# Four 128-column matmuls for one of 512 columns, and new slot tables, in a four-layer attention and expert kernel

## The chip, the cores and the metric

The kernel runs on one core of a Trainium2 chip. The metric is device time in microseconds (us), the median of several runs. Engines are named as in the profile: PE is TensorE (matmuls), PEld its weight loads, DVE VectorE, ACT ScalarE, POOL GpSimd, SP the SyncE queue that issues most DMAs.

## The reference

```python
x  = layernorm(L0_attn_x)                       # (2, 1024, 128) f32, no weights
out = L0_attn_x + transformer(x) + experts(x)

def transformer(x):                             # L=4 layers, D=128, H=16 heads of 8, F=512
    for i in range(4):
        xn = layer_norm(x, ln1_w[i], ln1_b[i])
        q, k, v = split(xn @ in_proj_w[i].T + in_proj_b[i])
        s = einsum('bhqd,bhkd->bhqk', q, k) / sqrt(8) + causal_alibi_mask
        x = x + softmax(s) @ v @ out_proj_w[i].T + out_proj_b[i]
        xn = layer_norm(x, ln2_w[i], ln2_b[i])
        x = x + gelu(xn @ ffn1_w[i].T + ffn1_b[i]) @ ffn2_w[i].T + ffn2_b[i]
    return layer_norm(x, final_w, final_b)

def experts(x):                                 # 8 experts, each row goes to its best two
    for e in range(8):
        acc += gate[e] * (gelu(x @ w1[e] + b1[e]) @ w2[e] + b2[e])
```

## The kernel before

**Phases, units, slots.** Attention of one layer for one of the two sequences ("row") is a phase; four layers and two rows make eight: "first", then "odd" and "even" three times in turn, then "last". A phase has four units of four heads. A unit has 24 slots, one for each pair of second-pass matmuls, and each slot has two halves. Slots are counted through a phase, 0 to 95, and halves 0 to 191. While a phase computes attention for one row, the projections, feed-forward layers and layer norms of the other row run between its slots. These pieces are called contents.

**The two passes.** In each unit PE makes the scores of the unit transposed (`p2_pair`, L1024, with mask matmuls L1030), ACT takes their exponentials (L830), and PE multiplies them with the values (`p2_values`, L1042). The row maximum that the exponential needs is found one unit ahead: PE makes the scores of the next unit (`p1_step`, L1005 and mask L1011, 40 steps to a unit) and DVE takes the maximum of each (`maximum`, L1296). The steps share two PSUM banks, 5 and 6 (in a few units also 7), so PE may write step k only when DVE is through with step k-2.

**Contents.** All contents of a phase share PSUM bank 7; each waits until the one before it has been taken out of the bank. `turn` brings the negated maxima of half a unit into rows (L916), ACT copies them (L799), and SP sends them into the operand `Qop` with four DMAs (L482). `wo` is the output projection (L975), taken out by DVE (L1243). `ln1` and `ln2` are the transposes behind a layer norm (L924), taken out by ACT (L790). `q`, `k` (L985) and `v` (L989) are projections, taken out by DVE. `h` is the first feed-forward layer, of the transformer (L944, chunks 0 and 1) or of an expert (L948, chunks 2 and 3), taken out by ACT (L803) or DVE (L1220); ACT's gelu (L812) follows, and `y` is the second layer (L961, L964) in four parts.

**The normalisation chain.** A unit's softmax sums go to DRAM. At a place in the order, DVE takes the reciprocal of them (`reciprocals`, L1273); SP writes it out (L505) and reads it back spread over the heads (L511, tile names `x<-orec`); DVE multiplies the attention result with it (`normalise`, L1278, tile names `x<-x`); only then may `wo` run.

**What sets the order.** Nothing is scheduled at run time. The dictionary `PLANS` holds, for each kind of phase, `pace` (how many first-pass steps stand in each half, one string of 48 digits for each unit), `contents` (slots of PE's pieces, and as the last number the half in which DVE, or the slot = half // 2 in which ACT, takes the piece out), and the slots of the gelus, of the layer-norm statistics (`stats1`, `stats2`), of the reciprocals (`recip`), of the normalisations (`norm`: the first number for this row's first half of the columns, the second for the other row's second half) and of the splits into bf16 parts (`hi`, `mid`). PE, DVE and ACT each walk through the same table in their own `phase` function and wait for each other by semaphores. In a half, DVE does the maxima first, then takes contents out, then does layer-norm and normalisation steps. SP and POOL have a fixed order written out in code.

**The lines that change.** An f32 matmul is shown in the trace as two records, each with its weight load. `h_piece` for chunks 0 and 1 and `project` for q and k issue one matmul of 512 columns; all other f32 pieces are already four matmuls of 128 columns.

## Time and profile before

| | |
|---|---|
| median of 3 runs | 1409.22 us (1408.23 to 1413.84) |
| profiled execution, its own time | 1407.19 us |
| its span, first to last instruction | 1405.4 us |
| busy share of the span | PE 85%, DVE 70%, ACT 62%, POOL 27%, PEld 43% |
| mean granted clock of PE | 0.95 |

Busy shares are averages over the span. A matmul's busy time holds the part of its latency that the next matmul overlaps, so a PE that is busy is not a PE at its peak; the distance from the start of one piece to the start of the next instruction tells more. In the timeline a row is a run of like instructions: start, length, engine, line, tiles, count, and in brackets the idle time of the engine before it with what ended it. The phases start at 78.3, 229.0, 392.9, 552.4, 720.9, 880.4, 1045.6 and 1203.9 us (first, odd, even, odd, even, odd, even, last).

### The profile page before, as it was taken

How to read it: one execution, taken by the hardware profiler on the slowest of the kernel's cores; microseconds unless marked ns; L12 is line 12 of the kernel's file. 1: busy time of each engine (PE TensorE's matmuls, PEld its weight loads, DVE VectorE, ACT ScalarE, POOL GpSimd, SP SyncE). 2: the span in 40 equal slices, each digit the busy share in tenths (PEclk: the TensorE clock that was granted, in tenths of full speed). 3: DMA queues.
4: the chain of work that ended last, by engine and by line, in shares of the span. 5: the costliest groups of instructions: out<-in, count | busy, mean ns of one | idle time of the engine just before them, and what ended most of it. 6: DMA issues, size and time to landing. Idle time of an engine off the chain costs nothing.

```text
span 1405.4 us, 29401 instructions
## 1 busy us (share of the span) xinstructions
PE 1201.6 (85%) x11804; PEld 600.9 (43%) x11804; DVE 983.4 (70%) x2114; ACT 867.5 (62%) x1115; POOL 378.3 (27%) x567
## 2 busy tenths in 40 slices
PE   3687898899888998889988899899988899888864
PEld 2333344445544444444544445444444444443323
DVE  5887677677776777667776677768777677656633
ACT  2055566767666666577567675676666676565742
POOL 3153712322131300322222220423203210133641
PEclk9589899999999999899999999999999999999978
DMA  8210532313240232304333131403423040211110
GB/s 256 87 49 22 183 102 84 110 64 120 82 143 26 84 98 68 111 27 130 108 93 93 64 115 35 148 19 123 122 68 102 21 160 29 67 49 40 48 54 16
DMA packets 108872, 120.14 MB, mean 85 GB/s; under 512 B 12096, under 2 KB 95168, under 8 KB 108736
## 3 DMA queue, kind: packets, MB, share of 16 engines
q1 hardware_dynamic: 100288, 90.38, 20.7%
q0 software_dynamic: 8448, 27.88, 6.5%
q8 instruction: 94, 1.54, 0.4%
q14 instruction: 42, 0.34, 0.1%
HBM read 78.63 MB, written 40.89 MB: 85 GB/s over the span
## 4 chain that ended last, share of the span: by engine, by line
PE 55%; DVE 25%; ACT 9%; issue 5%; DMA 4%; SPq 2%; POOL 1%; POOLq 0%; DVEq 0%; ACTq 0%
DVE mx L1296 17%; PE PS L1042 14%; PE PS L1005 11%; PE PS L1024 7%; ACT PR L830 4%; PE PS L961 4%; PE PS L944 3%; PE PS L964 3%; PE PS L948 2%; PE PS L985 2%; PE PS L1011 2%; DVE st L1186 2%; PE PS L924 1%; ACT hb L812 1%; PE PS L1030 1%
## 5 line engine op out<-in xcount | busy, mean ns | idle before, releaser
L1296 DVE TENSOR_REDUCE mx<-PS 128x1 f32<-128x512 f32 (+3 forms) x1280 | 753.6, 632 | 261.3 <-PE PS L1011 173.1
L830 ACT ACTIVATE PR<-PS 128x1024 f32<-128x1024 f32 (+3 forms) x768 | 596.0, 808 | 320.4 <-PE PS L1030 209.2
L1005 PE MATMUL PS<-Kop,Qop 64*128 64x512 bf16 (+3 forms) x1536 | 386.7, 339 | 102.5 <-DVE mx L1296 95.3
L1042 PE MATMUL PS<-PR,vbuf 128*32 128x512 f32 (+3 forms) x3072 | 336.8, 508 | 1.3 <-ACT PR L830 1.3
L1024 PE MATMUL PS<-Qop,Kop 64*128 64x512 bf16 (+3 forms) x1536 | 313.9, 334 | 16.0 <-ACT PR L830 10.4
L1005 PEld LDWEIGHTS PS<-Kop,Qop 64*128 64x128 bf16 x1536 | 107.4, 95 | 338.4 <-DVE mx L1296 257.6
L1024 PEld LDWEIGHTS PS<-Qop,Kop 64*128 64x128 bf16 x1536 | 97.3, 94 | 161.1 <-issue 74.3
L1011 PE MATMUL PS<-idb,mk 64*128 64x64 bf16 (+1 forms) x1536 | 164.3, 203 | 0.0
L1030 PE MATMUL PS<-idb,mk 64*128 64x64 bf16 x2048 | 147.8, 192 | 0.0
L1011 PEld LDWEIGHTS PS<-idb,mk 64*128 64x128 bf16 x1536 | 126.9, 97 | 45.5 <-issue 4.6
L631 POOL CAST mp<-negm 128x16 bf16<-128x16 f32 x64 | 16.5, 258 | 482.3 <-DVE negm L1303 482.2
L1030 PEld LDWEIGHTS PS<-idb,mk 64*128 64x128 bf16 x2048 | 120.1, 96 | 28.3 <-issue 2.6
L602 POOL TENSOR_TENSOR rstd<-ve,mhalf 128x4 f32<-128x4 f32 x40 | 42.0, 1050 | 225.1 <-DVE ve L1197 224.9
L1042 PEld LDWEIGHTS PS<-PR,vbuf 128*32 128x32 f32 x3072 | 63.5, 109 | 64.9 <-issue 38.3
L944 PE MATMUL PS<-xnT,wF 128*128 128x512 f32 x128 | 73.8, 669 | 7.7 <-ACT hb L803 5.2
L961 PE MATMUL PS<-wF,hb 128*128 128x128 f32 x512 | 72.4, 292 | 7.2 <-ACT hb L812 5.9
L803 ACT ACTIVATE hb<-PS,wF 128x512 f32<-128x512 f32 x64 | 44.0, 688 | 50.3 <-PE PS L944 50.0
L961 PEld LDWEIGHTS PS<-wF,hb 128*128 128x128 f32 x512 | 63.7, 199 | 17.5 <-ACT hb L812 9.5
L607 POOL TENSOR_TENSOR x<-x,parts 128x1024 f32<-128x1024 f32 x16 | 34.2, 2137 | 111.0 <-ACT parts L817 111.0
L799 ACT ACTIVATE mrow<-PS 12x512 bf16<-12x512 bf16 x64 | 37.0, 578 | 35.2 <-PE PS L916 34.8
L620 POOL TENSOR_TENSOR xr<-xr,wR 128x512 f32<-128x512 f32 x28 | 35.5, 1269 | 68.9 <-DVE xc L1209 68.9
L812 ACT ACTIVATE hb<-hb 128x2048 f32<-128x2048 f32 x26 | 49.7, 1910 | 0.3
(104 smaller groups left out, 1111.1 us busy)
## 6 DMA issues: line engine op xcount, KB each, us to landing
Qop<-qst SPq DMA_DIRECT2D x64, 256.0 KB, 2.7
Kop<-kst SPq DMA_DIRECT2D x64, 256.0 KB, 3.2
kst<-parts SPq DMA_DIRECT2D x32, 256.0 KB, 2.9
qst<-parts SPq DMA_DIRECT2D x16, 384.0 KB, 2.5
kst<-parts SPq DMA_DIRECT2D x32, 128.0 KB, 2.4
qst<-parts SPq DMA_DIRECT2D x16, 256.0 KB, 2.7
Qop<-mrow SPq DMA_DIRECT2D x256, 3.0 KB
onum<-osb SPq DMA_DIRECT2D x256, 16.0 KB
```

The source lines that it names most:

```text
L803: act.activation(hb[:, HBUF[k], f, :], PS[:, bank, :], ACT.Identity, bias=wF[:, 2 * F + f:2 * F + f + 1])\
L812: act.activation(hb[:, HBUF[chunk], :, :], hb[:, HBUF[chunk], :, :], ACT.Gelu).then_inc(S["s_gelu"], 1)
L830: act.activation(PR[:, c % 4, :, 0:n], PS[:, 2 * (c % 2):2 * (c % 2) + 2, 0:n], ACT.Exp)\
L944: last = pe.matmul(PS[:, bank, :], wF[:, P * f:P * f + P], xnT[:, row, 512 * c:512 * c + 512], start=True, stop=True)
L961: last = pe.matmul(PS[:, bank, P * j:P * j + P], hb[:, HBUF[k], m, P * j:P * j + P], wF[:, F + P * m:F + P * m + P], start=(m == 0), stop= ...
L964: last = pe.matmul(PS[:, bank, P * j:P * j + P], hb[:, HBUF[k], j, P * m:P * m + P], w2G[:, j, P * m:P * m + P], start=(m == 0), stop=(m = ...
L1005: last = pe.matmul(PS[:, bank, n * e:n * e + n], Qop[r, par, a, P * i:P * i + P], Kop[r, kb, a, 512 * c:512 * c + n], start=e == 0, stop=n ...
L1011: last = pe.matmul(heads_of_bank[:, :, at:at + ROWS], mk1[r, side, :], idb[r, r].unsqueeze(1).to_broadcast([ROWS, len(heads), ROWS]), star ...
L1024: last = pe.matmul(PS[:, 2 * (c % 2) + j, 0:n], Kop[r, kb, a, P * kt:P * kt + P], Qop[r, par, a, q0:q0 + n], start=True, stop=not DIAG[t])
L1030: last = pe.matmul(PS[:, 2 * (c % 2) + j, ROWS * side:ROWS * side + ROWS], mk2[r, side, :], idb[r, r], start=False, stop=side == 1)
L1042: last = pe.matmul(PS[32 * h:32 * h + 32, 4, q0 - 512 * qh:512], vbuf[:, par, kt, h, :], PR[:, 2 * (t % 2) + h // 2, h % 2, 0:n], start=t ...
L1296: dve.tensor_reduce(mx[:, par, i, 2 * heads[0] + j:2 * heads[-1] + j + 1:2, c], PS[:, bank, 0:n * len(heads)].rearrange("p (h n) -> p h n" ...
```

## The change

Two things. In `h_piece` (chunks 0 and 1) and in `project` (q and k) the one matmul of 512 columns becomes four of 128 columns with the same weights, into the same bank. And all four tables of `PLANS` are new: the same contents in the same order, with other slots, other halves in which they are taken out, and another distribution of the 40 first-pass steps of each unit. SP's and POOL's order is the same. Some rows of the tables, and the code:

```diff
 "first":
-            ((2,), 'turn0', 1, 2), ((13,), 'turn0', 0, 26), ...
+            ((2,), 'turn0', 1, 3), ((19,), 'turn0', 0, 38), ...
-            ... ((40,), 'ln1', 1, 80), ((40,), 'q', 1, 78), ((40,), 'k', 1, 80), ...
+            ... ((40,), 'ln1', 1, 78), ((40,), 'q', 1, 78), ((43,), 'k', 1, 85), ...
 "odd":
-        pace=("200001021210000202212101100102202010101002302011",
+        pace=("301100002000120021101120022012100101101300211111",
-            ((13,), 'wo', 1, 24), ((14, 15, 16, 17), 'y', 0, 39), ...
+            ((13,), 'wo', 1, 27), ((14, 16, 16, 17), 'y', 0, 40), ...
-        recip=(89, 8), norm=(95, 10), hi=(30, 46), mid=(33, 55), final=(55, 79)),
+        recip=(89, 7), norm=(95, 12), hi=(29, 47), mid=(34, 55), final=(58, 85)),
 "even":
-            ((1,), 'wo', 0, 3), ((1,), 'turn0', 1, 5), ...
+            ((0,), 'wo', 0, 1), ((1,), 'turn0', 1, 7), ...
-            ((23,), 'h', (1, 3), 46), ... ((60,), 'turn2', 0, 121), ...
+            ((25,), 'h', (1, 3), 51), ... ((65,), 'turn2', 0, 131), ...
-        recip=(90, 5), norm=(94, 11), hi=(32, 43), mid=(33, 49), final=(78, 79)),
+        recip=(88, 5), norm=(94, 12), hi=(29, 43), mid=(33, 49), final=(83, 84)),
 "last":
-              "000112210021010122120021000204002001102110001012",
+              "000013041010000402001031002321000101200100113100",
@@ h_piece
-                    last = pe.matmul(PS[:, bank, :], wF[:, P * f:P * f + P], xnT[:, row, 512 * c:512 * c + 512],
-                                     start=True, stop=True)
+                    for m in range(4):
+                        at = 512 * c + P * m
+                        last = pe.matmul(PS[:, bank, P * m:P * m + P], wF[:, P * f:P * f + P], xnT[:, row, at:at + P],
+                                         start=True, stop=True)
@@ project
-                    last = pe.matmul(PS[:, bank, :], wA[:, D * s:D * s + D], xnT[:, row, 512 * c:512 * c + 512],
-                                     start=True, stop=True)
+                    for m in range(4):
+                        at = 512 * c + P * m
+                        last = pe.matmul(PS[:, bank, P * m:P * m + P], wA[:, D * s:D * s + D], xnT[:, row, at:at + P],
+                                         start=True, stop=True)
```

Lines of the new kernel stand up to four lower than those of the kernel before; the order below prints each kernel with its own numbers.

The first place is DVE's order in the first unit of the first odd phase, from the reciprocal to the output projection of the second half. `x32<-x32` is the normalisation, `xr<-PS,xr` takes `wo` out, `mx<-PS` are maxima. Before:

```order
L1273 RECIPROCAL den<-den 64x128
L1296 TENSOR_REDUCE mx<-PS 128x1 x3
L1296 TENSOR_REDUCE mx<-PS 128x2 x2
L1296 TENSOR_REDUCE mx<-PS 128x1
L1278 TENSOR_TENSOR x32<-x32 128x512
L1296 TENSOR_REDUCE mx<-PS 128x1 x2
L1243 TENSOR_TENSOR xr<-PS,xr 128x512
```

The same place in DVE's order of the changed kernel:

```order
L1277 RECIPROCAL den<-den 64x128
L1300 TENSOR_REDUCE mx<-PS 128x1 x2
L1307 TENSOR_REDUCE negm<-mx 128x16
L1300 TENSOR_REDUCE mx<-PS 128x1 x4
L1300 TENSOR_REDUCE mx<-PS 128x2 x2
L1300 TENSOR_REDUCE mx<-PS 128x1 x2
L1282 TENSOR_TENSOR x32<-x32 128x512
L1300 TENSOR_REDUCE mx<-PS 128x1 x2
L1247 TENSOR_TENSOR xr<-PS,xr 128x512
```

Ten maxima and a small reduction stand between the reciprocal and the normalisation, where six maxima stood.

The second place is PE's order at the start of the first even phase: `wB,x32` is `wo` of the first half, `idb,mp` the `turn` behind it in the same bank, `PR,vbuf` the values. Before:

```order
L1042 MATMUL PS<-PR,vbuf 32x512 x4
L1005 MATMUL PS<-Kop,Qop 128x256 x2
L1011 MATMUL PS<-idb,mk1 128x2x64 x2
L1024 MATMUL PS<-Qop,Kop 128x512 x2
L1030 MATMUL PS<-idb,mk2 128x64 x4
L1005 MATMUL PS<-Kop,Qop 128x384
L1011 MATMUL PS<-idb,mk1 128x64 x2
L975 MATMUL PS<-wB,x32 128x128 x4
L916 MATMUL PS<-idb,mp 12x128 x4
```

The same place in PE's order of the changed kernel:

```order
L977 MATMUL PS<-wB,x32 128x128 x4
L1046 MATMUL PS<-PR,vbuf 32x512 x4
L1009 MATMUL PS<-Kop,Qop 128x128 x2
L1015 MATMUL PS<-idb,mk1 128x2x64 x2
L1028 MATMUL PS<-Qop,Kop 128x512 x2
L1034 MATMUL PS<-idb,mk2 128x64 x4
L1009 MATMUL PS<-Kop,Qop 128x256 x2
L1015 MATMUL PS<-idb,mk1 128x2x64 x2
L1009 MATMUL PS<-Kop,Qop 128x256 x2
L1015 MATMUL PS<-idb,mk1 128x2x64 x2
L916 MATMUL PS<-idb,mp 12x128 x4
```

`wo` has moved ahead of the values, and a pair of the second pass and several first-pass steps now stand between it and the `turn`.

The third place is PE's order in slots 8 and 9 of the first odd phase, where an `h` piece (`xnT,wF`) stands. Before:

```order
L1005 MATMUL PS<-Kop,Qop 128x512
L944 MATMUL PS<-xnT,wF 128x512
L1042 MATMUL PS<-PR,vbuf 32x128 x4
L1005 MATMUL PS<-Kop,Qop 128x128 x2
L1011 MATMUL PS<-idb,mk1 128x2x64 x2
```

In the changed kernel:

```order
L946 MATMUL PS<-xnT,wF 128x128 x4
L1046 MATMUL PS<-PR,vbuf 32x128 x4
L1009 MATMUL PS<-Kop,Qop 128x512
L1028 MATMUL PS<-Qop,Kop 128x384 x2
L1034 MATMUL PS<-idb,mk2 128x64 x4
```

The piece is now four instructions, and other first-pass steps stand around it.

## Rows read from the trace of the kernel before

**Rows 1.** The page: busy time of the engines; the chain that ended last.

```profile
PE 1201.6 (85%) x11804; PEld 600.9 (43%) x11804; DVE 983.4 (70%) x2114; ACT 867.5 (62%) x1115; POOL 378.3 (27%) x567
...
PE 55%; DVE 25%; ACT 9%; issue 5%; DMA 4%; SPq 2%; POOL 1%; POOLq 0%; DVEq 0%; ACTq 0%
```

**Rows 2.** The page's costliest groups: count, busy us, mean ns, idle before, releaser.

```profile
L1296 DVE TENSOR_REDUCE mx<-PS 128x1 f32<-128x512 f32 (+3 forms) x1280 | 753.6, 632 | 261.3 <-PE PS L1011 173.1
```

**Rows 3.** Waits in total: who for whom, us, times, longest us.

```profile
PE PS L1005 <- DVE mx L1296: 95.3, 217, 2.3
```

**Rows 4.** Groups by form on PE, columns as above.

```profile
L944 PE MATMUL PS<-xnT,wF 128*128 128x512 f32 x128 | 73.8, 669 | 7.7 <-ACT hb L803 5.2 <-ACT xnT L790 2.5
...
L985 PE MATMUL PS<-xnT,wA 128*128 128x512 f32 x64 | 39.4, 710 | 6.9 <-ACT xnT L790 4.2 <-DVE x L1248 2.5
```

**Rows 5.** Groups by form of PE's weight loads.

```profile
L961 PEld LDWEIGHTS PS<-wF,hb 128*128 128x128 f32 x512 | 63.7, 199 | 17.5 <-ACT hb L812 9.5 <-issue 7.0
```

**Rows 6.** Timeline of PE in the first odd phase, slots 10 to 15.

```profile
246.71 1.13 PE L944 MATMUL PS<-xnT,wF 128*128 128x512 f32 x2
247.77 0.34 PE L1024 MATMUL PS<-Qop,Kop 64*128 64x384 bf16 x2
...
252.80 0.39 PE L1005 MATMUL PS<-Kop,Qop 64*128 64x512 bf16 x1 [1.61 <-DVE mx L1296]
...
256.85 0.39 PE L1005 MATMUL PS<-Kop,Qop 64*128 64x256 bf16 x2 [0.91 <-DVE mx L1296]
...
257.40 1.16 PE L961 MATMUL PS<-wF,hb 128*128 128x128 f32 x8
258.49 0.39 PE L1005 MATMUL PS<-Kop,Qop 64*128 64x512 bf16 x2
```

**Rows 7.** Timeline of DVE, same stretch.

```profile
242.21 0.93 DVE L1273 RECIPROCAL den<-den 64x128 f32<-64x128 f32 x1
...
251.45 0.69 DVE L1278 TENSOR_TENSOR x<-x 128x512 f32<-128x512 f32 x1 [3.94 <-DMA x<-orec]
...
255.50 0.69 DVE L1243 TENSOR_TENSOR xr<-PS,xr 128x512 f32<-128x512 f32 x1 [2.17 <-PE PS L975]
```

**Rows 8.** Timeline of SP's queue, same stretch.

```profile
246.12 0.60 SPq L511 DMA_DIRECT2D x<-orec  x1
```

**Rows 9.** Timeline of PE, the same place in the second odd phase.

```profile
576.22 0.39 PE L1005 MATMUL PS<-Kop,Qop 64*128 64x512 bf16 x1 [1.42 <-DVE mx L1296]
...
581.01 0.60 PE L1005 MATMUL PS<-Kop,Qop 64*128 64x256 bf16 x2 [0.49 <-DVE mx L1296]
```

**Rows 10.** Timeline of PE, the same place in the third odd phase.

```profile
903.78 0.39 PE L1005 MATMUL PS<-Kop,Qop 64*128 64x512 bf16 x1 [0.92 <-DVE mx L1296]
...
907.86 0.39 PE L1005 MATMUL PS<-Kop,Qop 64*128 64x256 bf16 x2 [0.91 <-DVE mx L1296]
```

**Rows 11.** Windows, first units of odd phases one, two: busy us, PEclk, DMA share, GB/s.

```profile
229.00:275.80 46.80, 41.17 (x386) 19.66 (x381) 32.38 (x82) 30.08 (x40) 15.75 (x23) 1.00 0.30 94
552.40:603.00 50.60, 45.43 (x384) 22.38 (x379) 32.79 (x83) 30.52 (x41) 16.31 (x23) 0.90 0.31 95
```

**Rows 12.** Timeline of PE at the start of the first even phase, slot 1.

```profile
395.82 1.16 PE L975 MATMUL PS<-wB,x 128*128 128x128 f32 x8
397.93 0.38 PE L916 MATMUL PS<-idb,mp 128*12 128x128 bf16 x4 [0.94 <-DVE xr L1243]
```

**Rows 13.** Timeline of DVE just before it.

```profile
392.62 0.68 DVE L1278 TENSOR_TENSOR x<-x 128x512 f32<-128x512 f32 x1
```

**Rows 14.** Timeline of PE, first even phase, slots 22 and 23.

```profile
434.54 1.12 PE L944 MATMUL PS<-xnT,wF 128*128 128x512 f32 x2 [0.61 <-ACT hb L803]
```

**Rows 15.** Timeline of PE, first phase, slot 40, at half clock.

```profile
143.71 2.08 PE L985 MATMUL PS<-xnT,wA 128*128 128x512 f32 x2 [0.84 <-DVE x L1248]
```

**Rows 16.** Timeline of SP's queue in the third unit of the first even phase.

```profile
501.50 0.39 SPq L462 DMA_DIRECT2D Qop<-qst  x1
```

**Rows 17.** Timeline of PE, first step of the fourth unit, slot 72.

```profile
511.56 0.23 PE L1005 MATMUL PS<-Kop,Qop 64*128 64x128 bf16 x1
```

More of the change, by code:

```diff
@@ L74 @@
     "first": dict(
-        pace=("001201110303020030010040101010000103110014020200",
-              "001022011300021021030200021011100200001240002020",
-              "103100010021011011120111111200112110012100120210",
-              "101020101113011100111002100130040010201211001003"),
+        pace=("110111021101022110010050010001102110020016001001",
+              "022001020200211102020011202002100110020042012000",
+              "102002100012000021101111300214010100003210112100",
+              "000320011003101000311021000130030300121011010003"),
@@ L79 @@
         contents=(
[6 rows of a table removed]
-        gelu=(11, 19, 52, 85), stats2=(5, 18), stats1=(20, 35),
-        recip=(88, 3), norm=(93, 13), hi=(30, 48), mid=(35, 52), final=(72, 75)),
[6 rows of a table added]
+        gelu=(6, 18, 51, 86), stats2=(7, 24), stats1=(21, 35),
+        recip=(88, 4), norm=(95, 16), hi=(29, 51), mid=(34, 54), final=(71, 75)),
     "odd": dict(
-        pace=("200001021210000202212101100102202010101002302011",
-              "111100222002000201001111030210001120112011202001",
-              "110021021101200002002002020402011101101101012102",
-              "220102022000200000201113022000010022110102101021"),
+        pace=("301100002000120021101120022012100101101300211111",
+              "121200102111020002100110201110011012022111021010",
+              "012011110110020102002111021301102000022001011202",
+              "220100121101200100102002201202000140200020210011"),
@@ L93 @@
         contents=(
[12 rows of a table removed]
-        gelu=(13, 29, 61, 87), stats2=(2, 14), stats1=(21, 34),
-        recip=(89, 8), norm=(95, 10), hi=(30, 46), mid=(33, 55), final=(55, 79)),
[12 rows of a table added]
+        gelu=(13, 27, 60, 87), stats2=(2, 14), stats1=(20, 35),
+        recip=(89, 7), norm=(95, 12), hi=(29, 47), mid=(34, 55), final=(58, 85)),
     "even": dict(
-        pace=("211110200020012120011200110201101212000200202020",
-              "200002510021001120020010002202001100121102110021",
-              "000012112112200020010300020020012001111111101221",
-              "101210001020020011010102030521021011011100301100"),
+        pace=("011220011100020202102002020110102220001120002111",
+              "200120221102000210200200001410000011112101111012",
+              "010002211112030001030002021001010101211110201301",
+              "011101200020020010102002123402102100102020012000"),
@@ L113 @@
         contents=(
[10 rows of a table removed]
-        gelu=(13, 29, 61, 83), stats2=(1, 16), stats1=(20, 36),
-        recip=(90, 5), norm=(94, 11), hi=(32, 43), mid=(33, 49), final=(78, 79)),
[10 rows of a table added]
+        gelu=(13, 29, 59, 84), stats2=(0, 14), stats1=(19, 36),
+        recip=(88, 5), norm=(94, 12), hi=(29, 43), mid=(33, 49), final=(83, 84)),
     "last": dict(
-        pace=("040010011002011211202001102030001000021121020103",
-              "000112210021010122120021000204002001102110001012",
-              "001200011222110030010040000020004001030211001031",
+        pace=("130001111001110300201120101021110100050100011121",
+              "000013041010000402001031002321000101200100113100",
+              "000002212031101012010021110100100140001402002011",
@@ L130 @@
               "000000000000000000000000000000000000000000000000"),
         contents=(
[6 rows of a table removed]
-        gelu=(13, 25, 67, 84), stats2=(0, 15), stats1=(20, 35),
-        recip=(90, 4), norm=(95, 10), hi=(32, 48), mid=(35, 48), final=(80, 95)),
[6 rows of a table added]
+        gelu=(13, 25, 67, 81), stats2=(1, 15), stats1=(20, 35),
+        recip=(91, 5), norm=(92, 10), hi=(33, 47), mid=(35, 50), final=(80, 95)),
 }
```

68 rows, old and new, of the table contents are left out of this document.

## The prediction

> **What bounds the kernel now.** I read the page's busy times and its chain first: PE is busy 85% of the span, and of the chain that ends last 55% is PE's and 25% DVE's [rows 1]. So this is a PE-bound kernel that is held up by DVE. Where, the list of waits tells: PE waited 217 times for the maxima of the first pass, 95.3 us together [rows 3], and one maximum takes DVE 0.632 us [rows 2]. Two banks stand between them, so whatever stops DVE stops PE two steps later. The timeline shows which stops they are, and that is where I look for the new tables' worth. The mean over all slots hides it: the phases are nearly alike and the same few places come back three times.
>
> **The split into four.** Two records make one f32 matmul. There are 128 records of the feed-forward piece and 64 of the projections [rows 4], so 64 + 32 = 96 pieces change. A piece of 512 columns holds PE from 246.71 to 247.77, 1.06 us until the next instruction starts; a piece of four times 128 columns (the second feed-forward layer, same shape of work) from 257.40 to 258.49, 1.09 us [rows 6]. That is 0.03 us more for each, 96 x 0.03 = **+2.9 us**. The bounds are 0, if all of it falls where PE would wait anyway, and +2.9, as all other f32 pieces already run in this form. Nothing speaks for a gain: the result comes out later as well (1.16 against 1.13 us, [rows 6]). At half clock one 512 piece takes 2.08 us [rows 15], about twice the length, so I take the same difference there.
>
> One rule speaks against this part. The new form loads the same weights four times: eight loads for a piece where two stood. The rows show a load of 0.199 us [rows 5], and eight of them, 1.59 us, are longer than the whole 1.09 us of such a piece [rows 6]; so the loads must overlap each other's matmuls. The Trainium skill, page "TensorE: Matmul & The Clock Gate", Part 3 on row and column tiling, has weight loads overlap with matmuls in flight only where the row group differs, and these all use the full array; its section on LDWEIGHTS gives a load of 128 columns as 107 ns, by which six more loads would add an estimated 96 x 6 x 0.107 = 62 us. This case's rows are against the first of these, and I go by the rows.
>
> **The normalisation in the odd phases.** DVE ends the reciprocal at 242.21 + 0.93 = 243.14. The second transfer is issued at 246.12 [rows 8], and DVE, which has reached the normalisation after six maxima, stands still for 3.94 us until 251.45 [rows 7]: the chain from reciprocal to data takes 8.3 us. Then two maxima, and DVE stands 2.17 us more for `wo` [rows 7]. PE pays with 1.61 and 0.91 us [rows 6], in the second odd phase with 1.42 and 0.49 [rows 9], in the third with 0.92 and 0.91 [rows 10]: 2.52 + 1.91 + 1.83 = 6.3 us. The new table takes the reciprocal in slot 7 and the normalisation in slot 12 instead of 8 and 10. Five slots of this unit, 46.8 us [rows 11] over 24 = 1.95 us each, are 9.8 us against 8.3 + 0.93. The order shows ten maxima between the two, 6.3 us of DVE's own work, so some of the 8.3 us is covered by PE's `h` pieces and not by DVE; I expect a rest of the wait of 0 to 2 us that PE hardly feels. `wo` out is moved from half 24 to 27, behind more maxima, so the second stop shrinks as well. So up to **-6.3 us** go. What is late next is the gelu in slot 13, which the table leaves there.
>
> In the second odd phase PE's granted clock is 0.90 in this unit against 1.00 in the first, and the unit takes 50.6 against 46.8 us [rows 11]; the low stretch begins right behind the stop. If the stop goes, up to 3.8 us go with it; but such drops come at several places and need not stay away. I take half, **-1.9 us**, ends 0 and -3.8.
>
> **The start of the even phases.** `wo` and the `turn` behind it stand in one slot; both use bank 7, and PE stands 0.94 us until DVE has taken `wo` out [rows 12]. Now `wo` is one slot earlier with a pair and first-pass steps in between. Three phases: **-2.8 us**. The cost could be that `wo` now waits for the normalisation at the end of the phase before, and the values behind it on PE with it. That ends at 392.62 + 0.68 = 393.30 [rows 13], 0.4 us behind the start of slot 0, where PE does a pair of the second pass first; I cost it at nothing, at most 0.4 us three times.
>
> **Smaller places.** Of two `h` pieces in even slot 23 the second moves to slot 25; a piece there waits 0.61 us for ACT [rows 14], three times, **-1.8 us**. In the first phase `ln1`, `q` and `k` no longer stand in one slot; `k` waited 0.84 us for DVE there [rows 15], **-0.8 us**.
>
> **Late turns.** Two turns go late: even slot 60 to 65, first phase 13 to 19. SP works in order, and behind a turn's four DMAs stand the loads for the unit after next and the outputs. Before, the load is issued at 501.50 [rows 16] and its first reader on PE starts at 511.56 [rows 17], 10.1 us. Five mean slots, (552.4 - 392.9) / 96 = 1.66 us each, are 8.3 us, and the slowest transfer at hand (246.12 to 251.45) takes 5.3 us [rows 7, 8]: 8.3 + 5.3 - 10.1 = 3.5 us over. But the third even unit has no contents but its turns, so its slots are shorter than the mean, and most transfers are shorter. I cost it at nothing, at most 3.5 us in each even phase and once in the first phase.
>
> **The rest of the tables.** All pace strings are new. Counting the digits over 2 in the strings (steps for which PE has no free bank), weighted by the phases, gives 73 before and 77 now: 4 x 0.632 = 2.5 us if all of it shows, less in the odd phases, more in "last", whose second unit has 8 where it had 2. I take 0, with an end at a tenth of the other waits, 0.1 x (95.3 - 6.3) = 8.9 us, on both sides.
>
> **The sum.** Waits that go: 6.3 + 2.8 + 1.8 + 0.8 = 11.7 us. A removed wait is kept only as far as the next engine is ready. DVE is busy 32.38 of 46.80 us in the odd unit [rows 11], so it has room, but PE's other waits on it stay; between all and nothing I take three quarters, -8.8 us. With the clock -1.9 and the split +2.9 that is -7.8 us. The profiled execution would go from 1407.19 to 1399.4 us. It lies 2.0 us under the median of the runs, 1409.22, and the predicted median is **1401.4 us**.
>
> **Rivals.** *The waits come back:* DVE has the same number of maxima, and what PE doesn't wait for in slot 13 it waits for in slot 16. For it speaks that PE's waits are many and short (95.3 us in 217, [rows 3]); against it the room that DVE has. With a quarter kept, no gain of clock and the split paid: -2.9 + 2.9 = 0, 1409.2 us. *Late loads:* if the turns in even slot 65 and in the first phase's slot 19 bring the loads 3.5 us late, four times 3.5 = 14.0 us come on top of a gain that does not hold: 1409.2 + 14 = 1423 us, or 1415.4 with the forecast's gain. It decides from two of these places on; for it speaks SP's strict order, against it that the places stand in the unit with the shortest slots. *A better table:* all of the 11.7 us, all 3.8 of the clock, and a tenth of the other waits, 8.9: 1409.2 + 2.9 - 24.4 = 1387.7 us. *Loads in line:* if the repeated loads of one weight tile don't overlap, six more of 0.199 us on each of 96 pieces are 115 us, 1524 us; the second layer's pieces [rows 6] speak against it. *The order does nothing:* if the transfer is later by as much as the normalisation, the odd stop stays; that falls together with the first rival.
>
> **How the numbers follow.** About 0.5%, 7 us, is what a measurement of this kernel can tell from no change, so faster is below 1402.2 and slower above 1416.3. I give the forecast 0.42 (from 1395 to 1405, three quarters of it below 1402.2), the better table 0.16, the waits that come back 0.20, the late loads or a worse crowding 0.20, the loads in line 0.02. Faster: 0.32 + 0.16 = 0.48. Within: 0.10 + 0.20 = 0.30. Slower: 0.22. Eight in ten: from 1388, the better table, to 1418, in the late loads.
>
> **What would show it.** In the profile of the changed kernel: the wait of the normalisation for `x<-orec` gone from the three odd phases, and PE's waits in their slots 13 and 14 with it; the turn of even slot 1 without a wait; the split pieces at 1.09 us to the next start; the total of PE's waits for maxima some 6 to 10 us below 95.3. Wrong it would be with that total above 100 us, with waits of PE for `Kop<-kst` at the start of units, or with the split pieces above 1.2 us.

## The result

| | before | changed |
|---|---|---|
| median of 4 runs each | 1409.02 us | 1387.06 us (1385.87 to 1390.52) |
| profiled execution, its span | 1407.19, 1405.4 us | 1385.87, 1384.1 us |
| mean granted clock, profiled execution | 0.950 | 0.958 |

The ratio is 0.9841, 95% interval 0.9813 to 0.9869: 22 us faster. The prediction said faster by 7.8 us, 1401.4, with a range from 1388 to 1418. The sign came true, the size did not.

The page of the changed kernel, lines that answer to [rows 1, 2], and the row of the split `h` pieces:

```profile
PE 1195.6 (86%) x12380; PEld 664.2 (48%) x12380; DVE 986.9 (71%) x2114; ACT 869.7 (63%) x1115; POOL 378.5 (27%) x567
...
PE 59%; DVE 24%; ACT 9%; issue 5%; POOL 2%; DMA 1%; SPq 0%; POOLq 0%; DVEq 0%; ACTq 0%
...
L1300 DVE TENSOR_REDUCE mx<-PS 128x1 f32<-128x512 f32 (+3 forms) x1280 | 754.3, 632 | 268.2 <-PE PS L1015 171.1
...
L946 PE MATMUL PS<-xnT,wF 128*128 128x128 f32 x512 | 75.3, 294 | 6.3 <-ACT xnT L790 4.6
```

Read it together with [rows 1]. PE's idle time, span less busy, was 1405.4 - 1201.6 = 203.8 us and is 1384.1 - 1195.6 = 188.5 us, 15.3 less. PE's busy time fell by 6.0 us, although 576 matmul records were added. So some seven tenths of the 21.3 us by which the span fell is waiting that is gone; the rest goes with the higher granted clock (0.958 against 0.950), at which the same work takes less time. The experiments below part the gain in another way, over many runs, and again find both parts; the shares agree only roughly, as the slope used there would put 9 us of this pair of executions down to the clock.

The list of waits before, lines that the prediction did not need:

```profile
DVE x L1278 <- DMA x<-orec: 22.2, 5, 6.4
...
PE PS L944 <- ACT hb L803: 5.2, 17, 0.8
...
PE PS L916 <- DVE xr L1243: 2.8, 3, 0.9
...
PE PS L1005 <- DMA Kop<-kst: 0.5, 2, 0.3
```

The list of waits of the changed kernel; the first line answers to [rows 3]:

```profile
PE PS L1009 <- DVE mx L1300: 86.0, 200, 2.3
...
DVE x L1282 <- DMA x<-orec: 10.9, 2, 5.8
...
PE PS L946 <- ACT hb L803: 1.6, 9, 0.2
```

Waiting for maxima fell by 9.3 us, the rest of the 15.3 is spread over small waits for other things. But it did not fall where the prediction counted on it. These are the waits for maxima in the first odd and the first even phase of the kernel before:

```profile
PE PS L1005 <- DVE mx L1296: 10.6, 23, 1.6
...
PE PS L1005 <- DVE mx L1296: 9.8, 26, 0.8
```

The same two phases of the changed kernel:

```profile
PE PS L1009 <- DVE mx L1300: 11.4, 25, 1.1
...
PE PS L1009 <- DVE mx L1300: 7.7, 22, 0.8
```

In the three odd phases together they rose from 30.5 to 34.4 us, in the three even ones they fell from 29.6 to 21.9. The normalisation's wait for `x<-orec` is gone from the three odd phases (5 times before, 2 now, both at the end). The wait of the even `turn` for `wo` and PE's wait for `Kop<-kst` have no line any more.

DVE at the place of [rows 7], changed kernel:

```profile
234.25 0.93 DVE L1277 RECIPROCAL den<-den 64x128 f32<-64x128 f32 x1
...
245.36 0.68 DVE L1282 TENSOR_TENSOR x<-x 128x512 f32<-128x512 f32 x1
...
248.81 0.69 DVE L1247 TENSOR_TENSOR xr<-PS,xr 128x512 f32<-128x512 f32 x1 [1.57 <-PE PS L977]
```

PE of the changed kernel at the places of [rows 6] and [rows 12]:

```profile
240.79 1.16 PE L946 MATMUL PS<-xnT,wF 128*128 128x128 f32 x8
241.88 0.28 PE L1009 MATMUL PS<-Kop,Qop 64*128 64x128 bf16 x2
...
250.16 0.39 PE L1009 MATMUL PS<-Kop,Qop 64*128 64x512 bf16 x1 [0.73 <-DVE mx L1300]
250.70 1.16 PE L963 MATMUL PS<-wF,hb 128*128 128x128 f32 x8 [0.16 <-ACT hb L812]
...
390.70 1.13 PE L977 MATMUL PS<-wB,x 128*128 128x128 f32 x8 [0.43 <-issue]
...
394.34 0.39 PE L916 MATMUL PS<-idb,mp 128*12 128x128 bf16 x4
```

The normalisation stands without a bracket, 11 us behind its reciprocal; `wo` costs PE 0.73 us in place of 0.91. The split piece holds PE from 240.79 to 241.88, 1.09 us. The `turn` of the even phase has no bracket.

Windows of the changed kernel: the first two units of the first odd phase and the first unit of the second, as in [rows 11] (start and end, length, then busy us of PE, PEld, DVE, ACT, POOL, then the granted clock, the DMA share and GB/s; a clock of 1.00 is the upper of PE's two levels, 2.4 GHz, and a lower mean has stretches at 1.2 GHz in it):

```profile
224.60:271.30 46.70, 41.49 (x424) 24.83 (x422) 33.62 (x85) 30.59 (x41) 15.68 (x22) 1.00 0.32 99
271.30:312.60 41.30, 37.26 (x406) 21.63 (x404) 30.45 (x62) 29.86 (x37) 10.46 (x18) 1.00 0.21 67
...
544.90:591.60 46.70, 41.52 (x425) 24.84 (x423) 33.63 (x85) 30.63 (x41) 15.68 (x22) 1.00 0.34 105
```

Here is the first surprise. The stop is gone, yet the first unit takes 46.7 us at full clock where it took 46.8. Only the drop of the clock in the second odd phase (50.6 at 0.90) is gone. The waits that the prediction removed there were replaced: in this unit of the first odd phase PE waits 4.0 us for maxima after 5.1, and 1.6 us for other engines after 0.2.

### The profile page after: what moved, and what is told of

It is laid out like the page before. It is cut to its first block, busy times and chain, and to the rows that moved or that the text cites. A ratio compares the mean times of both kernels' runs of the same rounds, so it can differ in the third digit from the quotient of the medians.

```text
span 1384.1 us, 30549 instructions
## 1 busy us (share of the span) xinstructions
PE 1195.6 (86%) x12380; PEld 664.2 (48%) x12380; DVE 986.9 (71%) x2114; ACT 869.7 (63%) x1115; POOL 378.5 (27%) x567
## 4 chain that ended last, share of the span: by engine, by line
PE 59%; DVE 24%; ACT 9%; issue 5%; POOL 2%; DMA 1%; SPq 0%; POOLq 0%; DVEq 0%; ACTq 0%
PE PS L1046 16%; DVE mx L1300 16%; PE PS L1009 11%; PE PS L1028 7%; PE PS L946 5%; PE PS L963 4%; ACT PR L830 3%; PE PS L966 3%; PE PS L950 3%; PE PS L1015 2%; ACT hb L812 2%; PE PS L1034 2%; PE PS L989 2%; DVE st L1190 2%; ACT L812 1%
## 5 line engine op out<-in xcount | busy, mean ns | idle before, releaser
L1028 PE MATMUL PS<-Qop,Kop 64*128 64x512 bf16 (+3 forms) x1536 | 317.6, 333 | 13.5 <-ACT PR L830 11.4
L1034 PE MATMUL PS<-idb,mk 64*128 64x64 bf16 x2048 | 158.7, 192 | 0.0
L1015 PEld LDWEIGHTS PS<-idb,mk 64*128 64x128 bf16 x1536 | 126.3, 97 | 44.0 <-issue 3.6
L631 POOL CAST mp<-negm 128x16 bf16<-128x16 f32 x64 | 16.5, 257 | 474.6 <-DVE negm L1307 474.6
L1034 PEld LDWEIGHTS PS<-idb,mk 64*128 64x128 bf16 x2048 | 126.9, 96 | 27.3 <-issue 1.5
L946 PE MATMUL PS<-xnT,wF 128*128 128x128 f32 x512 | 75.3, 294 | 6.3 <-ACT xnT L790 4.6
L963 PE MATMUL PS<-wF,hb 128*128 128x128 f32 x512 | 69.2, 285 | 7.6 <-ACT hb L812 5.2
L946 PEld LDWEIGHTS PS<-xnT,wF 128*128 128x128 f32 x512 | 64.6, 199 | 22.1 <-issue 14.7
```

The costliest lines, as they stand in the source:

```text
L946: last = pe.matmul(PS[:, bank, P * m:P * m + P], wF[:, P * f:P * f + P], xnT[:, row, at:at + P], start=True, stop=True)
L963: last = pe.matmul(PS[:, bank, P * j:P * j + P], hb[:, HBUF[k], m, P * j:P * j + P], wF[:, F + P * m:F + P * m + P], start=(m == 0), stop= ...
L1015: last = pe.matmul(heads_of_bank[:, :, at:at + ROWS], mk1[r, side, :], idb[r, r].unsqueeze(1).to_broadcast([ROWS, len(heads), ROWS]), star ...
L1028: last = pe.matmul(PS[:, 2 * (c % 2) + j, 0:n], Kop[r, kb, a, P * kt:P * kt + P], Qop[r, par, a, q0:q0 + n], start=True, stop=not DIAG[t])
L1034: last = pe.matmul(PS[:, 2 * (c % 2) + j, ROWS * side:ROWS * side + ROWS], mk2[r, side, :], idb[r, r], start=False, stop=side == 1)
```

## The experiments

Each kernel was timed in turn with the kernel before on the same chip. One thing has to be taken out of the comparison first. The mean granted clock differs between executions of one kernel: the 102 runs of the kernel before that stand beside these experiments lie between 0.942 and 0.957, and a straight line through them gives 1.16 us less for each 0.001 more. The table splits each difference of means with that slope into what the clock explains and a rest at equal clock. This is arithmetic on runs, not an experiment on the clock. It has some support: a line through the runs of each other kernel falls by 0.8 to 1.2 us, and the scatter of the runs gives each rest a 95% interval of 0.7 to 2.1 us to either side.

| kernel | median us | ratio to before, 95% interval | clock, of before beside it | difference = clock + rest, us |
|---|---|---|---|---|
| split_only | 1402.75 | 0.9959 (0.9932 to 0.9987) | 0.9559, 0.9506 | -5.0 = -6.2 + 1.2 |
| tables_only | 1388.67 | 0.9849 (0.9815 to 0.9884) | 0.9562, 0.9506 | -21.0 = -6.5 - 14.5 |
| norm_only | 1405.39 | 0.9978 (0.9958 to 0.9998) | 0.9517, 0.9506 | -3.5 = -1.3 - 2.2 |
| only_odd | 1405.34 | 0.9973 (0.9955 to 0.9992) | 0.9555, 0.9506 | -3.6 = -5.7 + 2.1 |
| only_first | 1406.44 | 0.9986 (0.9967 to 1.0005) | 0.9538, 0.9505 | -1.9 = -3.9 + 2.0 |
| only_even | 1391.59 | 0.9881 (0.9849 to 0.9912) | 0.9503, 0.9505 | -16.5 = 0.2 - 16.7 |
| only_last | 1402.91 | 0.9969 (0.9946 to 0.9993) | 0.9511, 0.9505 | -4.6 = -0.7 - 3.9 |
| pool_norm | 1398.85 | 0.9928 (0.9904 to 0.9952) | 0.9554, 0.9505 | -9.3 = -5.6 - 3.7 |
| even_wo | 1413.55 | 1.0007 (0.9985 to 1.0029) | 0.9467, 0.9496 | 1.2 = 3.3 - 2.0 |
| even_head | 1411.52 | 1.0001 (0.9978 to 1.0023) | 0.9463, 0.9496 | 0.3 = 3.7 - 3.5 |
| even_tail | 1404.68 | 0.9967 (0.9940 to 0.9993) | 0.9494, 0.9496 | -4.7 = 0.2 - 4.9 |
| even_two | 1403.57 | 0.9948 (0.9921 to 0.9975) | 0.9473, 0.9489 | -7.1 = 1.9 - 9.0 |
| pool_after | 1388.83 | 0.9844 (0.9808 to 0.9880) | 0.9543, 0.9496 | -22.2 = -5.6 - 16.7 |
| odd_mix | 1390.84 | 0.9838 (0.9810 to 0.9865) | 0.9520, 0.9489 | -20.8 = -3.6 - 17.3 |
| odd_mix_late | 1387.80 | 0.9841 (0.9806 to 0.9876) | 0.9562, 0.9489 | -21.8 = -8.4 - 13.4 |

The five parts alone (split and four tables) have rests of 1.2 + 2.1 + 2.0 - 16.7 - 3.9 = -15.3 us. The changed kernel's four runs have a mean of 1387.6 us at 0.956; the 102 runs of before 1409.5 at 0.950. Of those -21.9 us the slope explains 6 x 1.16 = 7.0, and -14.9 remain. Within these intervals (2.4 us for the sum, 1.2 for the whole) the parts add up at equal clock.

### The split and the tables apart

split_only has the new code with the tables of the kernel before, tables_only the new tables with single matmuls of 512 columns. The first is shown against the kernel before, the second against the changed kernel, both at `h_piece`; `project` is changed likewise.

```diff
@@ split_only
-                    last = pe.matmul(PS[:, bank, :], wF[:, P * f:P * f + P], xnT[:, row, 512 * c:512 * c + 512],
...
+                    for m in range(4):
+                        at = 512 * c + P * m
+                        last = pe.matmul(PS[:, bank, P * m:P * m + P], wF[:, P * f:P * f + P], xnT[:, row, at:at + P],
...
@@ tables_only
-                    for m in range(4):
-                        at = 512 * c + P * m
-                        last = pe.matmul(PS[:, bank, P * m:P * m + P], wF[:, P * f:P * f + P], xnT[:, row, at:at + P],
...
+                    last = pe.matmul(PS[:, bank, :], wF[:, P * f:P * f + P], xnT[:, row, 512 * c:512 * c + 512],
...
```

> The kernel before with the four matmuls of 128 columns and the old tables. Theory of the prediction: 96 pieces at 0.03 us more each, so 2.9 us longer, 1412 us. Rival, the split is worth something by itself (shorter instructions leave PE's queue sooner, or fewer drops of the clock): 1409 us or less, and the new tables carry less than the 22 us. A split piece should hold PE 1.09 us to the next start in both.

> The new tables with the old matmuls of 512 columns. If the split costs 2.9 us whatever the tables are: 1387.1 - 2.9 = 1384 us, better than both kernels. If the tables were placed for split pieces and need them, or the split gains by itself: 1387 us or more.

The split alone is faster, by 0.4%, where a loss was expected. The trace shows the expected cost where the clock is full. Windows of split_only, the first two units of the first even phase:

```profile
392.10:439.50 47.40, 41.91 (x438) 25.04 (x434) 34.38 (x87) 30.51 (x41) 17.90 (x27) 1.00 0.35 105
439.50:483.10 43.60, 38.62 (x404) 21.86 (x398) 30.45 (x62) 29.81 (x38) 8.11 (x11) 1.00 0.18 55
```

Windows of the kernel before, units one, two and four of that phase:

```profile
392.90:440.10 47.20, 41.66 (x391) 19.69 (x386) 34.41 (x87) 30.47 (x41) 17.74 (x27) 1.00 0.34 106
440.10:483.60 43.50, 38.52 (x380) 19.18 (x374) 30.45 (x62) 29.81 (x38) 8.13 (x11) 1.00 0.17 55
...
511.60:552.40 40.80, 37.59 (x387) 20.14 (x388) 28.13 (x49) 24.64 (x31) 2.01 (x10) 0.92 0.17 51
```

Units with split pieces are 0.1 to 0.2 us longer, at equal clock the kernel is 1.2 us slower; the gain comes with the clock, 0.9559 against 0.9506. With the new tables the clock is 0.9562 without the split, and then the split brings nothing that can be measured (0.9841 and 0.9849). The tables alone are the whole gain, the split alone is worth a quarter of it, and the two don't add.

### The normalisation of the odd phases

norm_only moves only the reciprocal, the normalisation and `wo` out; only_odd takes the whole odd table.

```diff
@@ "odd", norm_only
-            ((13,), 'wo', 1, 24), ...
+            ((13,), 'wo', 1, 27), ...
-        recip=(89, 8), norm=(95, 10), ...
+        recip=(89, 7), norm=(95, 12), ...
@@ PLANS, only_odd
-    "odd": table of the kernel before
+    "odd": new table
```

> The kernel before, of the odd table only the reciprocal (slot 8 to 7), the normalisation (slot 10 to 12) and the half in which wo is taken out (24 to 27) changed. The prediction's main term: DVE's stop for x<-orec goes, 6.3 us of PE's waits with it, three quarters kept, and the low clock of the second odd phase: 1409 - 4.7 - 1.9 = 1402.4 us. Rival, the stop is not what PE loses by, since the next wait (gelu, banks) ends at the same time: first units of the odd phases stay at 46.4 to 46.8 us and the time is 1409 us, or 1405 where only the clock drop of the second odd phase goes.

> The kernel before with the whole odd table of the change (old matmuls). Prediction: the odd table carries the largest share, 6.3 us of waits and 1.9 us of clock, 1401 us. Rival from the trace after, where the first units of the odd phases are no shorter (46.7 us) apart from the clock drop in the second: three odd phases together 497.6 to 493.3 us, less 1 us for the pieces not split: 1404 us, so the odd table gives a quarter of the gain at most.

Both give 0.2 to 0.3%, far less than the 6.3 us of waits. DVE no longer stops for the normalisation, but PE does, one slot later. PE of norm_only in slot 13 of the first odd phase:

```profile
251.49 0.33 PE L916 MATMUL PS<-idb,mp 128*12 128x128 bf16 x3 [1.60 <-POOL mp L638]
```

POOL of norm_only just before; `mp` is what the `turn` reads:

```profile
240.28 1.04 POOL L655 DMA_INDIRECT w1G<-in_moe,wsel  x1 [0.28 <-POOL wsel L652]
241.62 0.95 POOL L655 DMA_INDIRECT w1G<-in_moe,wsel  x1 [0.30 <-issue]
...
249.14 1.19 POOL L664 DMA_INDIRECT w2G<-in_moe,wsel  x1 [0.30 <-issue]
250.34 0.22 POOL L631 CAST mp<-negm 128x16 bf16<-128x16 f32 x1
...
251.21 0.23 POOL L638 TENSOR_TENSOR mp<-mres,mp 128x16 bf16<-128x16 f32 x1
```

POOL works in order, and eight gathers of expert weights, of which the first two and the last stand here, hold its queue for 10 us, one every 1.25 us. The reduction needs nothing of them: in pool_norm, below, it starts at 239.97. In the kernel before this was hidden behind the stop. DVE's second stop, for `wo`, did not shrink here as the prediction had it: behind the late `turn`, in a stretch at half clock, it grew from 2.17 us to 4.18.

```profile
254.80 0.69 DVE L1243 TENSOR_TENSOR xr<-PS,xr 128x512 f32<-128x512 f32 x1 [4.18 <-PE PS L975]
```

pool_norm takes that wait away too, by putting the gathers behind the reduction:

```diff
@@ "odd" as in norm_only; phase of POOL
-                    if j == 0 and f is not None and q is not None:
-                        g = group_of(2 if b == 1 else 3, b, f)
-                        weights_1(g, base)
-                        weights_2(g, None)
...
                         max_parts(U + 1, 1 - par, 0)
+                    if j == 0 and f is not None and q is not None:
+                        g = group_of(2 if b == 1 else 3, b, f)
+                        weights_1(g, base)
+                        weights_2(g, None)
```

> The kernel with the normalisation moved, and POOL's eight weight gathers of the first units put behind the preparation of the maxima for the next turn. In the run with the normalisation moved alone DVE's stop was gone, but PE waited 1.60 us in odd slot 13 for POOL's L638, which had stood behind eight gathers of 1.25 us each. If POOL's queue is what took the place of the stop: that wait goes, first units of the odd phases from 46.1 to 44.5 us, 1405.4 - 4.8 = 1400.6 us. Rival, the gelu of slot 13 holds PE at the same time: units stay at 46 us, 1405 us.

It came to 1398.85 us: with POOL out of the way the odd first units take 44.7 to 44.9 us at full clock, against 46.1 in norm_only. POOL was the next in line. Against norm_only the table has 5.8 us more gain, of which 4.3 go with the clock and 1.5 stand at equal clock; so it is not shown that all of the 1.2 us and more in each of these three units was kept. Behind it stands the gelu that the prediction named; PE of pool_norm in slot 14:

```profile
253.48 1.16 PE L961 MATMUL PS<-wF,hb 128*128 128x128 f32 x8 [1.44 <-ACT hb L812]
```

In the changed kernel the `turn` of the first odd unit doesn't wait for POOL; the likely reason is the new pace in front of it. pool_after moves the gathers there; odd_mix and odd_mix_late give the changed kernel the old first unit of the odd phases (with the new normalisation), with and without POOL's gathers moved. For pool_after the edit is the one shown above; for the other two, in part:

```diff
@@ "odd", odd_mix and odd_mix_late
-        pace=("301100002000120021101120022012100101101300211111",
+        pace=("200001021210000202212101100102202010101002302011",
-            ((1,), 'wo', 0, 3), ((4,), 'turn0', 1, 8), ...
+            ((1,), 'wo', 0, 2), ((3,), 'turn0', 1, 2), ...
```

> The changed kernel with one step of POOL moved: the gathers of the expert weights that stand ahead of the unit's reduction of maxima now stand behind it. In the kernel before with the odd normalisation moved, this gave 6.5 us. Theory (in the changed kernel the new odd pace has the turn wait for POOL no longer): 0 to -3 us against the changed kernel, 1384 to 1387 us. Rival (POOL is still what the first unit of the odd phases ends on): odd first units fall from 46.7 to 45 us, -5 us, about 1382 us. If the gathers come too late for the experts' layers there, it is slower than 1387 us.

> The changed kernel with the first unit of the odd phases taken from the kernel before (pace and contents; the new slots 7 and 12 of reciprocal and normalisation and half 27 of wo are kept), and POOL's gathers behind the reduction of maxima. Theory (the new odd pace loses in the first unit what the normalisation gains: 46.7 us at full clock where the old pace with POOL moved has 44.7 to 44.9): three odd first units 1.9 us shorter, -5.7 us, about 1381 us, the fastest of all. Rival (the gain of the other units hangs on the new first unit, or is taken back by the granted clock): within 2 us of the changed kernel.

> The same as the run with the mixed odd table, with POOL's order as it was. Theory (with the old pace the turn of slot 13 waits for POOL, 1.60 us in the kernel before with the normalisation moved): the first units of the odd phases are 1.2 to 1.5 us longer than with POOL moved, so 4 us more, about 1385 us, and the wait on POOL's mp is in the trace. Rival (the new even table in front starts the gathers earlier, so POOL is in time): the same time as with POOL moved, no wait on POOL.

pool_after is the same as the changed kernel (0.9844 and 0.9841). odd_mix_late shows the wait for POOL again, in slot 13:

```profile
246.75 0.33 PE L866 MATMUL PS<-idb,mp 128*12 128x128 bf16 x3 [1.55 <-POOL mp L588]
```

odd_mix is without it, but not faster. Its first two units of the first odd phase:

```profile
228.90:274.50 45.60, 40.70 (x428) 24.03 (x422) 33.23 (x85) 30.06 (x40) 16.18 (x23) 1.00 0.31 98
274.50:317.20 42.70, 38.40 (x408) 22.39 (x404) 31.10 (x65) 30.22 (x38) 10.63 (x18) 1.00 0.23 71
```

Against the changed kernel's 46.7 and 41.3 the first is 1.1 us shorter and the second 1.4 us longer: what the old pace gains, the unit behind it gives back. The 42.7 us come back in all three odd phases of odd_mix and of odd_mix_late, at full clock. I had priced units one by one, and that is one reason why the 1381 us was missed. The other is the clock, 0.9520 against 0.956: at equal clock odd_mix is 2.4 us better than the changed kernel (rests of -17.3 and -14.9, each give or take about one), and the clock takes it back. None of the three is measurably faster than the changed kernel.

### The other tables

```diff
@@ PLANS, only_first, only_even, only_last
-    "first" / "even" / "last": table of the kernel before
+    "first" / "even" / "last": new table
```

> The kernel before with the first table of the change alone. In the two traces the first phase went from 150.8 to 145.9 us, and all of it stands in its second unit (49.6 to 43.5), where the kernel before has 13.6 us at half clock and the changed one none. If the separated k and the lost clock drop are real: 1408 - 4.9 = 1403 us. Rival, the drop is chance and the table at full clock is no better (units 3 and 4 are 0.5 and 1.1 us longer): 1408 us or more.

> The kernel before with the even table alone. Between the traces the three even phases went from 477.4 to 469.7 us: first unit 1.5 us shorter each time, second 0.6 longer, fourth 1 to 3 shorter. If that is the table's: 1408 - 7.7 = 1400 us, more than the odd table's 2.7. Rival, the fourth units' part was clock (low stretches there in both): 1408 - 3 x 0.9 = 1405 us.

> The kernel before with the last table alone. Between the traces the last phase with what follows went from 201.5 to 196.6 us. If that is the table's: 1403 us. Rival, its crowded second unit (2.2 us longer) eats it and the rest was clock: 1408 us. The parts odd -2.7, first, even and last must add to the tables' -19.4 us if the phases are independent.

The last table gives what was expected of it; its gain stands in its first unit, 54.4 us at a clock of 0.94 before and 47.8 at 1.00 in only_last. Its second unit, which the prediction called crowded, takes 40.0 us in both, but at 1.00 where it had 0.91, so at full clock it is longer. The first table is no faster than the old one, and at equal clock 2.0 us slower. The even table carries the gain, with no change of the clock. The same phase of only_even as shown above of the kernel before:

```profile
391.90:437.10 45.20, 41.57 (x396) 20.17 (x394) 34.45 (x88) 30.59 (x40) 18.10 (x28) 1.00 0.36 108
437.10:481.10 44.00, 40.25 (x382) 19.46 (x376) 31.02 (x62) 30.41 (x39) 7.76 (x9) 0.96 0.20 61
...
509.00:548.00 39.00, 37.24 (x381) 19.68 (x382) 28.05 (x49) 24.70 (x32) 1.64 (x7) 0.91 0.15 46
```

The first unit is 2.0 us shorter, the fourth 1.8; the second is longer with the clock at 0.96 in it (at 1.00 the same pace takes 42.8 us in even_two, below). Four kernels take the even table apart: even_wo moves `wo`, the turn behind it and the first layer-norm statistics alone; even_head has the whole first unit (its pace and its contents to the last `h`), even_two the second unit too, even_tail the fourth unit alone.

```diff
@@ "even", even_wo
-            ((1,), 'wo', 0, 3), ((1,), 'turn0', 1, 5), ...
+            ((0,), 'wo', 0, 1), ((1,), 'turn0', 1, 7), ...
-        ... stats2=(1, 16), ...
+        ... stats2=(0, 16), ...
@@ "even", even_head
-        pace=("211110200020012120011200110201101212000200202020",
+        pace=("011220011100020202102002020110102220001120002111",
@@ "even", even_two, as even_head and
-              "200002510021001120020010002202001100121102110021",
+              "200120221102000210200200001410000011112101111012",
@@ "even", even_tail
-              "101210001020020011010102030521021011011100301100"),
+              "011101200020020010102002123402102100102020012000"),
```

> The kernel before with one move of the even table: wo one slot earlier (slot 0, taken out in half 1), both first turns taken out in half 7, the statistics behind it from slot 0. All paces are the old ones. Theory (the prediction's term): the turn's wait of 0.94 us goes in three phases, -2.8 us, 1405 us. Rival (the gain of the even table lies in how the first-pass steps are dealt out, not in this move): the turn's wait goes, but PE then waits as long for the next maximum; the even phases' first units stay at 47.2 us and the time at 1407 to 1409 us.

> The kernel before with the whole first unit of the new even table: its pace string and the slots of its contents; the other three units are old. Theory (the even table's 15.7 us lie mostly in the first and the fourth unit, and come from the new pace): the three first units go from 47.2 to about 45.2 us, -6 us, about 1401.5 us, and PE's waits for maxima fall by about 2 us in each. Rival (what one unit gains the next gives back, so that only the whole table gains): second units grow by as much, 1406 to 1409 us.

> The kernel before with the whole fourth unit of the new even table: its pace string, turn3 to the last y, the last gelu, the reciprocal of slot 88; the rest is old. Theory (as for the first unit): the three fourth units go from 40 to 41 us to about 39 us, -5 us, about 1402.5 us. Rival (the fourth unit's gain hangs on the first unit of the odd phase behind it, where the POOL queue sets the end): the odd phases' first units grow by what is gained, 1406 to 1409 us.

> The kernel before with the first and the second unit of the new even table (paces, contents to slot 47, statistics, splits); units three and four are old. Theory (the first unit's gain is kept only with the pace of the second that belongs to it: with the whole new even table the first two even units, counted at full clock, are 2.0 and 1.2 us shorter, with the new first unit alone the second is 0.9 us longer): three times 3.2 us, -9.6 us at equal clock, about 1399 us. Rival (the gain belongs to the phase as a whole, units three and four with it): no more than the first unit alone gave at equal clock, -3 us, about 1406 us.

In even_wo the turn's wait is gone, as its PE timeline shows:

```profile
398.55 0.39 PE L916 MATMUL PS<-idb,mp 128*12 128x128 bf16 x4
```

At equal clock that is worth 2.0 us, give or take 1.1, but this kernel's clock was lower, and its time is the same as before: inconclusive for the sum, clear for the wait. The units themselves are 0.4 us shorter (47.2 to 46.9 in each of the three phases), less than half of the 0.94 us. Windows of even_head, the first two units of that phase:

```profile
395.70:440.80 45.10, 41.51 (x395) 20.10 (x393) 34.57 (x87) 30.58 (x40) 16.46 (x24) 1.00 0.37 109
440.80:487.00 46.20, 41.29 (x382) 19.89 (x377) 30.58 (x62) 29.94 (x39) 9.31 (x14) 0.96 0.18 54
```

The same two of even_two:

```profile
396.10:441.20 45.10, 41.49 (x394) 20.09 (x392) 34.41 (x88) 30.51 (x40) 17.99 (x28) 1.00 0.36 108
441.20:484.00 42.80, 38.92 (x382) 19.12 (x376) 30.91 (x62) 30.38 (x39) 7.82 (x10) 1.00 0.20 64
```

The new first unit alone is 2.1 us shorter, and the old second unit behind it grows from 43.5 to 46.2 us, with a drop of the clock in it. With the new second unit too that becomes 42.8. What is shorter in the first unit is not the waiting for maxima, as was expected, but mostly the named waits. The first unit of the first even phase before:

```profile
PE PS L1005 <- DVE mx L1296: 2.2, 5, 0.7
PE PS L944 <- ACT hb L803: 1.2, 4, 0.6
PE PS L916 <- DVE xr L1243: 0.9, 1, 0.9
```

In even_head the wait for maxima there is 2.7 us, that of the `h` pieces for `hb` 0.2, and the `turn` doesn't wait. In the fourth unit it is the other way: the wait for maxima falls from 2.9 to 1.1 us in even_tail. So the rests go from -2.0 (`wo` alone) to -3.5 (first unit), -9.0 (first and second) and with even_tail's -4.9 to -13.9 of the table's -16.7; the last 2.8 I did not separate. Between these kernels only paces and slots differ, so they are what gains; which step of a pace gains, and why the clock falls in one order and not in another, is not settled.

## Why the prediction was wrong in size

**The step that failed is the rest of the tables**, taken at 0 with an end of 8.9 us on both sides. At equal clock it was some -11 to -13 us in the even table (-16.7, less 6.0 for its three first units, which hold the named places, or less the 3.5 that even_head kept) and -3.9 in "last"; the rest of the odd table cost 4.3 (+2.1 against norm_only's -2.2), the first table 2.0. Together that is -8 to -11 us where 0 stood. I had counted digits over 2 in the strings, by which the new paces looked slightly worse. That count is no measure of a unit's time: by it the even table hardly changes, and it gained most. That it leaves out whether DVE is free just then, and whether the next unit begins with its banks empty, is my reading; no run tests it. The end of the range missed the result, 1387.06 us, by 1 us; it allowed a tenth of the waits for maxima, while 6.0 of the 15.3 us of PE's idle time were waits for other things and the clock gave more than its upper end.

**The odd normalisation, -6.3 us, three quarters kept,** missed too. The stop went as foretold, and alone it gave 2.2 us at equal clock, not 4.7. What was late next was not the gelu but POOL's gathers; the gelu came behind them. In the whole odd table even this was lost (+2.1).

**The clock, -1.9 us,** was the other mis-sized term: the mean of all runs rose by 0.006, by the slope 7.0 us, above the term's end of 3.8. The place named, the first unit of the second odd phase, went from 0.90 to 1.00, but that the stop caused the drop is not shown. only_even keeps the old odd table, and DVE stops there for 3.1 us, and yet it has:

```profile
548.02:594.28 46.26, 41.24 (x385) 19.63 (x379) 32.84 (x83) 30.60 (x41) 16.29 (x23) 1.00 0.34 106
```

In the two profiled executions most of the rise stands in the second unit of the first phase, which I had not priced. Window of the kernel before:

```profile
108.30:157.90 49.60, 40.06 (x354) 17.85 (x351) 32.55 (x67) 24.86 (x34) 24.36 (x30) 0.86 0.24 76
```

The same unit of the changed kernel:

```profile
108.40:151.90 43.50, 35.71 (x375) 18.17 (x377) 31.73 (x67) 24.47 (x34) 22.27 (x27) 1.00 0.26 85
```

This drop goes with the table: in the traces of the eleven kernels with the old first table this unit has a clock of 0.86 to 0.89, in those of the six with the new one 0.92 to 1.00. In only_first the gain of this unit is not all kept: the first and the fourth unit of the phase run at 0.90 and 0.89, where the kernel before has 0.92 and 0.96.

**The split, +2.9 us,** was right as a price at full clock, 1.09 us a piece and 1.2 us at equal clock in all (give or take 0.7), between the bounds of 0 and 2.9. "Nothing speaks for a gain" was wrong: alone the kernel gained 0.4%, with the clock. The loads in line did not occur. The group of the split pieces' weight loads in the changed kernel:

```profile
L946 PEld LDWEIGHTS PS<-xnT,wF 128*128 128x128 f32 x512 | 64.6, 199 | 22.1 <-issue 14.7 <-ACT hb L803 6.1
```

The weight loads of the piece whose matmuls take 1.16 us from 240.79:

```profile
240.79 0.97 PEld L946 LDWEIGHTS PS<-xnT,wF 128*128 128x128 f32 x8
```

Eight loads of a mean 0.199 us are 1.59 us in sum, but here they occupy 0.97 us of this piece, as their records overlap each other. So the prediction's step, that 1.59 us do not fit into 1.09 and the loads must therefore overlap the matmuls, does not follow from the sum, and 115 us for loads in line was too high by the same reading. That loads and matmuls overlap shows in the two rows: both fill most of the same 1.09 us. The Trainium skill, page "TensorE: Matmul & The Clock Gate", in Part 2's step-by-step section, has loads pulled ahead of a running matmul also where they go to the background weight buffer. These rows agree with that and not with the rule on row groups alone.

**The start of the even phases, -2.8, and `h`, -1.8:** the waits went as foretold, and the first units are 6.3 us shorter in even_head, more than the 4.6 of the two. That even_wo has 2.0 us and even_head 3.5 at equal clock, near three quarters of 2.8 and of 4.6, is in part luck: even_wo's units show 1.1 us, and even_head's 3.5 is what was left when the old second units had given back, by an estimate at full clock, 0.9 us each. **Late turns** were rightly costed at nothing: PE's waits for `Kop<-kst`, the sign that was named, go from 0.5 us to none. **First `k`:** not separated; the first table as a whole is within its interval of no change, and 2.0 us slower at equal clock. **The forecast total of waits for maxima,** 6 to 10 us below 95.3, came out with 9.3 by luck: in the odd phases, which were to carry it, these waits rose by 3.9 us, and they fell in the even phases and in the first and last.

Of the rivals the better table, 1387.7 us at a chance of 0.16, is what happened, in time and not in its working: I gave it all named waits, which were not all kept, too little for the clock, and nothing that tells which paces gain.

## What to carry to other kernels

A table of slots can't be priced from the stops that stand out: in this kernel the paces of neighbouring units belong together, so swap one unit and read the length of the next before believing the gain. When a stop is removed, follow every in-order queue that feeds the next step, POOL's among them, since what it hid is what comes next. Where the granted clock moves with every edit, compare its mean over many runs before a few microseconds are put down to the edit.

## What the runs showed of the hardware

- Among executions of one kernel 0.001 of mean granted clock went with 1.16 us of 1409.5, and kernels of nearly the same work ranged from 0.946 to 0.956 in the mean. With 96 pieces split, which adds a little work, the mean was 0.9559 against 0.9506; behind the new tables the split made no such difference (0.9562 without it, 0.956 with it).
- A drop of the clock can belong to an order and not to chance: the second unit of the first phase had 0.86 to 0.89 in each of eleven kernels with one table and 0.92 to 1.00 in each of six with another.
- An indirect DMA holds POOL's own queue: 0.95 us and 0.30 us until the next, eight in a row 10 us.
- Eight f32 weight loads of a mean 0.199 us occupied 0.97 us in a piece of 1.09 us, beside that piece's matmuls.
